# Filling TensorE's lead-in of the second 16-head cross-attention with products that nobody reads

## What was changed

Unread products of 512 columns (bf16 ones by ones) are put ahead of the slots of the attention of layer 2: 24 ahead of slot (-2, 1), whose work is the turn of the first normed rows; two or three in slots (-2, 4), (-2, 7) and (-2, 8); two in each of (-2, 10) to (-2, 15); one or two in each of (-1, 1) to (-1, 15); one in each of (0, 1) to (0, 5). That makes 74. In the lead-in they write a bank that holds the second score stream later (`ST0`), from batch 0 on the bank of the values (`OUT0`), which is not in use before slot (0, 6). The attention of layer 0 keeps its products and their bank.

```diff
+HELD2 = {(-2, 1): 24, (-2, 4): 2, (-2, 7): 3, (-2, 8): 3, **{(-2, n): 2 for n in range(10, 16)},
+         **{(-1, n): 1 if n in (1, 4, 7, 8, 13) else 2 for n in range(1, 16)}, **{(0, n): 1 for n in range(1, 6)}}
...
             if load_all is not None and (b, n) == (-2, 1):
                 pe_hold_clock_early(K, OUT0, HEAD_HOLDS[1])
                 pe.wait_ge(scaled.sem, scaled.after(0))
-            if load_all is not None:
-                pe_hold_clock_early(K, OUT0, HELD0.get((b, n), 0))
+            pe_hold_clock_early(K, ST0 if load_all is None and b < 0 else OUT0, (HELD0 if load_all is not None else HELD2).get((b, n), 0))
             pe_score_pair(K, pe, s, h, b, n)
```

## The computation

```python
x = x + tanh(g_ffn[1]) * moe(rmsnorm(...))           # end of layer 1
# layer 2: cross-attention, 16 heads of 8 features, 256 queries, 256 keys per batch
xn = layernorm(x)
q = xn @ Wq.T + bq
k, v = split(ctx @ Wkv.T + bkv)                       # ctx has 96 features
attn = softmax(q @ k.T / sqrt(8))                     # per head
x = x + tanh(g_xattn[2]) * ((attn @ v) @ Wo.T + bo)
```

## Where the time went without the edit

| | us |
|---|---|
| median of 3 executions | 1293.06 |
| lowest and highest of them | 1291.25, 1293.8 |
| span of the profiled execution, first to last instruction | 1291.0 |
| TensorE products busy in the span | 1097.1 (85%) |
| TensorE weight loads | 722.1 (56%) |
| VectorE | 736.7 (57%) |
| ScalarE | 590.5 (46%) |
| GpSimd | 654.3 (51%) |

### Profiler output for the unedited kernel

How to read it: one execution, slowest core, us unless ns; L and a number is a source line. 1 busy time by engine, 2 the same in 40 slices (tenths; PEclk the granted TensorE clock), 3 DMA queues, 4 the chain that set the end, 5 groups by cost and what they waited for, 6 DMA issues and landing times. The chain is left out here.

```text
span 1291.0 us, 24027 instructions
## 1 busy us (share of the span) xinstructions
PE 1097.1 (85%) x8603; PEld 722.1 (56%) x8618; DVE 736.7 (57%) x2377; ACT 590.5 (46%) x1245; POOL 654.3 (51%) x1228
## 2 busy tenths in 40 slices
PE   8999645789999997999987968998998989993793
PEld 3444223347777873455445824553777757773693
DVE  5788387456545426887633357884455544445243
ACT  1687645245555443677421216877222345531220
POOL 5353183686655348654042644543223378647363
PEclk7799956899999995999757957998898989975897
DMA  4000090000000002000004499000100000001673
GB/s 137 19 2 2 14 130 2 0 2 1 1 1 1 1 1 73 1 2 3 1 25 150 138 158 143 5 2 2 47 1 1 1 1 1 2 19 45 189 221 134
DMA packets 54874, 54.19 MB, mean 42 GB/s; under 512 B 9787, under 2 KB 45905, under 8 KB 54758
## 3 DMA queue, kind: packets, MB, share of 16 engines
q1 hardware_dynamic: 49702, 44.75, 17.3%
q0 software_dynamic: 3712, 6.35, 1.5%
q10 hardware_dynamic: 1344, 1.57, 0.3%
HBM read 31.99 MB, written 21.97 MB: 42 GB/s over the span
## 5 line engine op out<-in xcount | busy, mean ns | idle before, releaser
L548 DVE TENSOR_REDUCE x_minus_max<-banks 128x2 f32<-128x512 f32 x256 | 167.8, 686 | 39.4 <-PE banks L534 37.4
L556 ACT ACTIVATE x_probs<-banks 128x512 f32<-128x512 f32 x256 | 145.5, 597 | 52.0 <-PE banks L540 49.8
L534 PE MATMUL banks<-x_kT,x_qT 32*128 32x256 bf16 x512 | 95.2, 303 | 15.9 <-DVE x_minus_max L548 9.5
L1843 DVE CUSTOM_DVE_ANT_0 x_work<-banks,hide_later_keys 128x128 f32<-128x128 f32 (+1 forms) x256 | 79.8, 352 | 27.0 <-PE banks L1956 25.5
L540 PE MATMUL banks<-x_qT,x_kT 32*128 32x256 bf16 x512 | 87.2, 284 | 3.6 <-ACT x_probs L556 3.4
L1887 ACT ACTIVATE x_work<-banks 128x384 f32<-128x384 f32 x128 | 62.6, 495 | 57.9 <-PE banks L1962 57.3
L1260 DVE TENSOR_REDUCE x_minus_max<-banks 128x2 f32<-128x512 f32 x64 | 43.2, 686 | 56.8 <-PE banks L1517 56.8
L573 PE MATMUL banks<-x_probs,x_v_with_ones 128*32 128x256 f32 x1024 | 71.1, 397 | 2.9 <-ACT x_probs L556 2.9
L534 PEld LDWEIGHTS banks<-x_kT,x_qT 32*128 32x128 bf16 x512 | 27.4, 95 | 77.3 <-DVE x_minus_max L548 43.1
L1547 PEld LDWEIGHTS banks<-x_v_with_one,x_probs 128*128 128x128 f32 x512 | 60.4, 192 | 5.6 <-issue 5.6
L3566 POOL DMA_INDIRECT f_returned_rows<-f_tile_out,f_tile_rows x46 | 45.3, 984 | 34.4 <-issue 19.0
(11 more groups left out here) (616 smaller groups left out, 3032.6 us busy)
## 6 DMA issues: line engine op xcount, KB each, us to landing
f_sorted_rows<-f_row_without_home SPq DMA_DIRECT2D x10, 845.0 KB, 21.1
w_f_moe<-in_f_experts SPq DMA_DIRECT2D x11, 578.0 KB, 4.0
f_sorted_rows<-f_row_without_home SPq DMA_DIRECT2D x5, 903.0 KB, 22.5
y_resident<-in_f_w SPq DMA_DIRECT2D x10, 384.0 KB
f_tile_rows<-f_sorted_rows SPq DMA_DIRECT2D x23, 130.0 KB, 2.7
w_f_wg<-in_f_w SPq DMA_DIRECT2D x5, 384.0 KB, 3.5
w_f_wu<-in_f_w SPq DMA_DIRECT2D x4, 384.0 KB
w_f_wd<-in_f_w SPq DMA_DIRECT2D x4, 384.0 KB, 3.9
```

Of the source, the lines that this page charges most:

```text
L534: mm = nc.tensor.matmul(K.PS[:, SMAX0 + m % 2, t * S:(t + 1) * S], h["qT"][r, c % 3, g, t * P:(t + 1) * P], h["kT"][r, c % 3, g, :], start ...
L548: K.nc.vector.tensor_reduce(h["nm"][:, b % 2, :, n], K.PS[:, SMAX0 + n % 2, :].rearrange("p (t n) -> p t n", t=T), AX_X, ALU.max, negate=T ...
L556: K.nc.scalar.activation(h["p"][:, n % (2 * HG)], K.PS[:, ST0 + n % 2, :], ACT.Exp).then_inc(s["p"].sem, 1)
L1843: ins = nc.vector.tensor_tensor_reduce(unused[:, m % 2, t, 0:w], K.PS[:, TOP + m % 2, t * P:t * P + w], hide[:, t, 0:w], -1.0, -HIDE, ALU. ...
```

## A guess before measuring

It took TensorE at half clock to slow the lead-in and TensorE to bound later laps; savings of 1.5, 3.1 and 0.3 us sum to 4.9, so 1293.1 - 4.9 = 1288.2 us; predicted 1288.5, range 1284 to 1298.

## Measured

New time over old: 0.9951, so close to no change.

| | before | after |
|---|---|---|
| median of 20 executions, us | 1293.12 | 1286.63 |
| lowest and highest, us | 1285.45, 1297.29 | 1278.41, 1294.26 |
| ratio, 95% interval | | 0.9951 [0.9934, 0.9969] |
| span of the profiled execution, us | 1291.0 | 1278.1 |

The ratio is a gain of 6.3 us (0.49% of 1293.12), between 4.0 and 8.5.

What follows compares the result with a forecast made beforehand.

Steps and rivals of the forecast that it cites:

- The 24 products end before the first normed rows and delay nothing: Wait before layer 2's attention: 24 products take 5.3 us, end near 749.3 us, ahead of the rows at 750.85.
- Closing the idle gap carries the clock: Wait for the first normed rows: idle gap shrinks from 6.91 to about 1.5 us and the full clock should survive it.
- 1.5 us saved up to the first score: From 750.8 to 757 us: TensorE's 3.98 us, less a key turn of about 1.0 us, halved; about 1.5 us saved.
- 0.3 us saved among the first maxima: First row maxima of layer 2's attention: a saving of 0.3 us, added to the sum without further working.
- 3.1 us in the two laps that follow: Second to fourth key and value product: 34.39 us becomes two full-clock laps of 15.65, 31.3 together, saving 3.1 us.
- The gain reaches the end: After the lead-in: later laps are bound by TensorE, so the 4.9 us should reach the end, 1293.1 to 1288.2 us.
- The way to the other side: Lead-in: clock falls anyway, some 40 products add 17.8 us less about 4, about 1307 us; slower by over 0.2%: 0.19.

## Review

### Why the prediction was right in its size and wrong in some of its steps

The forecast was 1288.5 us, with a sum of 4.9 us saved; 1286.63 was measured, with 6.3 us saved (4.0 to 8.5). The main cause: with the products, TensorE does the lead-in of the attention at the full clock (1.00 in the profile's rows) and no longer at half from 748.7 to 789.7 us. The stretch from the first normed rows to the key and value product of batch 4 fell from 62.00 to 55.04 us, the same work plus 50 products that nobody reads. That the sum came so near owes something to luck: two of its terms were 0.3 and 0.5 us too high and one 1.9 too low, which partly cancel.

- *The 24 products end before the first normed rows and delay nothing: held.* They took 5.34 us, and TensorE still waited 1.76 us for GpSimd's rows, where it had waited 6.91. The Trainium skill, page "TensorE: Matmul & The Clock Gate", section "Back-to-back issue gap", gives N / 2.4 + 2.5 ns as the isolated gap of a product of N columns at the full clock, which makes an estimate of 215.8 ns for 512 columns, and about 131 ns as the sustained one. The trace agrees with the first and not with the second: two such products hold the chain for 0.43 us behind full-width work, and 24 in a row took 222 ns each. Between two narrow scores a pair holds it for 0.54 us.
- *Closing the idle gap carries the clock: this step put the weight in the wrong place.* The forecast was that the clock lives through a gap cut to about 1.5 us. With the 24 products alone the clock was at half again 2.6 us after the first rows and stayed so for 34 us; the stretch took 59.78 us and the kernel's ratio to before was 0.9995 [0.9961, 1.0029]. In those 2.6 us TensorE was busy for 1.42, against 2.49 with the products of the slots. With the 50 products of the slots alone the clock fell in the wait and was back 6.1 us after the first rows; the stretch took 56.51 us. The filled slots are what kept the clock here, and they also brought it back.
- *1.5 us saved up to the first score: about right.* From the first rows to the first score it was 7.00 us (750.85 to 757.85) and is 5.82 (740.39 to 746.21), 1.2 saved, as several of these steps wait for ScalarE, GpSimd and VectorE.
- *0.3 us saved among the first maxima, from the first score to the key and value product of batch 1: wrong.* These slots went from 4.96 us (757.85 to 762.81) to 5.12 (746.21 to 751.33). Two products and two scores fill 0.86 us per slot, more than VectorE's 0.69 for a maximum, so the faster clock was spent on the fill.
- *3.1 us in the two laps that follow, each from one batch's key and value product to the next one's: mis-sized; they gave 5.0.* The laps went from 34.39 to 29.38 us. The yardstick, the lap of 15.65 us right after, held a gap of 0.76 us that none of the other five kernels profiled here showed. A later steady lap is 14.72 us, and two of them 29.44, which would have given 34.39 - 29.44 = 4.95.
- *The gain reaches the end: held in the executions, not in the one pair of profiles.* The median fell by about what the stretch lost. The profiled pair differs by 12.9 us because, beside the 7.0 of the stretch, layer 0's attention, which was not changed, took 7.9 us less there, the end of layer 2's attention 5.4 more, and the rest 3.4 less. In the six profiles of this study, of the kernels before and after and of four with only part of the products or with a thinner fill, layer 0's attention ran from 128.97 to 136.90 us with the same code, in step with its time at half clock (6.8 to 30.7 us). The Trainium skill, same page, section "What's actually happening", says that the number of slow products at the start varies between runs of one kernel; these profiles show a variation of that kind inside a kernel.
- *The way to the other side, about 1307 us if the clock falls all the same: wrong as a mechanism.* It took the fallen clock to last, as it had in layer 0 under a thin fill, and priced some 40 products at 0.44 us. With the 24 products left out and the wait of 6.89 us open the clock did fall, but the products of the slots brought it back before the first score, and those run at half stood mostly where TensorE would have waited for others: the first score came 7.29 us after the first rows, against 7.00 in the kernel before. Even the thinner fill of layer 0's attention (30 products in place of the 50), put behind the 24, left the stretch at 55.74 us; its clock was at half for 10.2 us only.

With the 24 products alone the clock fell 3.6 us before the first score, in the waits of the preparation. Whether the narrow scores (32 rows of the array) are why a busy TensorE stays at half later was not isolated by a run. The Trainium skill, same page, section "Part 3: Packing small matmuls — row/col tiling", says that most of the array sits idle in a product with fewer than 128 rows; in the kernel with the 24 alone TensorE was 14.14 of 17 us busy, 7.87 of them with such scores, and stayed at half.

### What to carry to other kernels

Where TensorE's clock falls in a lead-in of short waits and narrow products, closing the long wait ahead of it may not be enough: here the clock held through only when the slots were filled too, to 0.86 us a slot where a steady one takes 0.92 (14.72 us for 16). Unread products brought a fallen clock back here as well as held it, so their price is what they add in line (at least 1.6 us in one lap, for 2.4 us in the next); a fill of 30 products in place of 50 was only 0.70 us behind. Take a steady lap without stray gaps as the yardstick, and where the clock varies between executions compare the stretch that was changed, and the medians of many executions, and not the spans of two profiles.

### What the runs showed that I had not expected

- With the 24 products alone TensorE at half clock was busy for 14.14 of 17 us and stayed there, while in the kernel with the 50 products of the slots alone the full clock was back 6.1 us after the first rows, with TensorE busy for 6.36 of 6.40 us.
- One and the same code in layer 0 took between 128.97 and 136.90 us in six profiles, with the time at half clock between 6.8 and 30.7 us; the profile of the kernel before was the longest of them.
